# A decoder layer on eight cores: fillers at other places, four LSTM steps ahead instead of five, another order of the maxima and of the expert biases

## The diff under test

Five LSTM steps ahead of the loop become four, so the loop takes one more and the second half's preparation (tables `PREP_*`, with `P` one larger) stands up to one round later. Ahead of the loop, `fill(2)` becomes `fill(3)`, one more filler is put behind the turn of the normed rows, and the third LSTM step goes behind the first query. In the loop, `turn_max` goes from ahead of a tile's scores to behind them and `spread_max` from behind to ahead; a filler stands in rounds 13, 14, 15 and 16 instead of 13 and 15. At the end two fillers are dropped, and the biases and the turn of the second half's rows stand between the experts. The one late piece of the context's split stays in the round where it was.

```diff
--- before.py
+++ after.py
@@ -47,7 +47,7 @@
 FIRST = 4
 END = SLOTS + WEIGH_LAG
 
-AHEAD = 5
+AHEAD = 4
 PAIRED = 8
 BATCHED = 6
 END_SUMS = 3
@@ -194,12 +194,12 @@
 
 
 
-        PREP_PE = {(P, 0): "head", (P + 5, 2): "attend", (P + 8, 1): "turn", **{(P + 10 + n, 0): n for n in range(4)}}
-        PREP_ACT = {(P, 2): "sigma", (P + 1, 2): "precision", (P + 3, 2): "square", (P + 4, 2): "weights", (P + 5, 0): "squares", (P + 8, 2): "turned",
-                    **{(P + 10 + n, 2): n for n in range(4)}}
+        PREP_PE = {(P, 0): "head", (P + 5, 2): "attend", (P + 8, 2): "turn", **{(P + 9 + n, 2): n for n in range(4)}}
+        PREP_ACT = {(P, 2): "sigma", (P + 1, 2): "precision", (P + 3, 2): "square", (P + 4, 2): "weights", (P + 5, 0): "squares", (P + 9, 0): "turned",
+                    **{(P + 10 + n, 0): n for n in range(4)}}
         PREP_DVE = {(P + 1, 0): "heads", (P + 1, 2): "shift", (P + 2, 0): "scan", (P + 3, 0): "difference",
                     (P + 4, 0): "argument", (P + 6, 0): "norm", (P + 6, 2): "add", (P + 6, 3): "stats", (P + 7, 0): "moments",
-                    (P + 7, 1): "variance", (P + 8, 0): "scale", **{(P + 11 + n, 1): n for n in range(4)}}
+                    (P + 7, 1): "variance", (P + 8, 0): "scale", **{(P + 10 + n, 1): n for n in range(4)}}
         PREP_POOL = {P + 6: "norm", P + 7: "power", P + 8: "bias"}
         BESIDE_ADD = {P + 2: ("mu_step", 7), P + 3: ("apart", 2), P + 4: ("gauss_arg", 2)}
         FFN_PE = {**{(F + n, 2): ("project", n) for n in range(4)}, (F + 8, 0): ("turn", 0), (F + 9, 2): ("logits", 0), (F + 13, 2): ("choose", 0), (F + 15, 2): ("bias", 0)}
@@ -212,9 +212,9 @@
         TABLES_AT = {2 + n: n for n in range(7)}
         SPLIT_AT = {(7 + 2 * n if n < 8 else 14 + n): n for n in range(PIECES * B)}
         SPLIT_LATE = [n for t, n in SPLIT_AT.items() if t > T[0] - 2]
-        LATE_SPLITS = 2
-
-        FILLED_ROUNDS = (13, 15)
+        LATE_SPLITS = {2 * n + 2: late for n, late in enumerate(SPLIT_LATE)}
+
+        FILLED_ROUNDS = (13, 14, 15, 16)
 
 
         SUMS_AT = {CH * (n + 1) + WEIGH_LAG + 1: n for n in range(UNITS - 2)}
@@ -677,20 +677,20 @@
                     input_part(T[0], S, (2, 3))
                 if t in FOLD_AT:
                     fold(FOLD_AT[t])
+            pe.wait_ge(s["rows_done"], 1)
             prepare(0, "head")
             lstm_step(T[0])
-            pe.wait_ge(s["rows_done"], 1)
-            fill(2, WARM_BANK[0])
+            fill(3, WARM_BANK[0])
             lstm_step(T[0] + 1)
             prepare(0, "attend")
             fill(7, WARM_BANK[0])
             prepare(0, "turn")
+            fill(1, WARM_BANK[1])
+            prepare(0, 0)
             lstm_step(T[0] + 2)
-            prepare(0, 0)
-            lstm_step(T[0] + 3)
             prepare(0, 1)
             prepare(0, 2)
-            lstm_step(T[0] + 4)
+            lstm_step(T[0] + 3)
             prepare(0, 3)
 
             def beside(k, place):
@@ -704,12 +704,12 @@
                 if k in STEP_AT:
                     lstm_step(STEP_AT[k])
                 beside(k, 0)
+                if j == 2 and 0 < n <= UNITS:
+                    spread_max(n - 1)
+                if k < SLOTS:
+                    scores(k)
                 if j == 1 and 0 < n <= UNITS:
                     turn_max(n - 1)
-                if k < SLOTS:
-                    scores(k)
-                if j == 2 and 0 < n <= UNITS:
-                    spread_max(n - 1)
                 if k in FILLED_ROUNDS:
                     fill(1, WARM_BANK[1])
                 beside(k, 1)
@@ -727,19 +727,18 @@
             expert_bias(0)
             for n in range(4):
                 project(1, n)
-            for e in range(1, E):
-                expert(0, e)
+
+            expert(0, 1)
+            expert(0, 2)
             expert_bias(1)
-            need(pe, "recip_copied", UNITS - SENT)
-            fill(1, EXPERT_BANK[1][2])
+            turn_tokens("3", xn3, 1, FFN_BANK)
+            expert(0, 3)
             expert_bias(2)
-            turn_tokens("3", xn3, 1, FFN_BANK)
-            need(pe, "u_taken", UNITS)
-            fill(1, EXPERT_BANK[1][3])
-            expert_bias(3)
             logits(1)
             for e in range(E):
                 expert(1, e)
+                if e == 0:
+                    expert_bias(3)
                 if e == 1:
                     turn_hidden(0)
             output(0)
@@ -866,15 +865,13 @@
             gates(t + 1)
             cell_tanh(t + 1)
             prepare(0, "turned")
+            prepare(0, 0)
             gates(t + 2)
             cell_tanh(t + 2)
-            prepare(0, 0)
+            prepare(0, 1)
+            prepare(0, 2)
             gates(t + 3)
             cell_tanh(t + 3)
-            prepare(0, 1)
-            prepare(0, 2)
-            gates(t + 4)
-            cell_tanh(t + 4)
             prepare(0, 3)
 
             def beside(k, place):
@@ -904,9 +901,8 @@
                 if k in STEP_AT and len(COPIES[k]) < 2:
                     cell_tanh(STEP_AT[k])
                 beside(k, 1)
-                if k == LATE_SPLITS:
-                    for n in SPLIT_LATE:
-                        split_hi(n)
+                if k in LATE_SPLITS:
+                    split_hi(LATE_SPLITS[k])
                 if 0 <= k - EXP_LAG < SLOTS:
                     exponential(k - EXP_LAG)
                 beside(k, 2)
@@ -1267,14 +1263,12 @@
             for step in ("add", "stats", "moments", "variance", "scale"):
                 prepare(0, step)
             cell_update(t + 2)
+            prepare(0, 0)
             state(t + 2)
+            prepare(0, 1)
             cell_update(t + 3)
-            prepare(0, 0)
+            prepare(0, 2)
             state(t + 3)
-            prepare(0, 1)
-            cell_update(t + 4)
-            prepare(0, 2)
-            state(t + 4)
             prepare(0, 3)
 
             def beside(k, place):
@@ -1312,9 +1306,8 @@
                 beside(k, 3)
                 if k - 8 in SUMS_AT:
                     take_u(SUMS_AT[k - 8])
-                if k == LATE_SPLITS + 1:
-                    for n in SPLIT_LATE:
-                        split_lo(n)
+                if k - 1 in LATE_SPLITS:
+                    split_lo(LATE_SPLITS[k - 1])
             for j in range(LAST_POOL + 1, CH):
                 if j == CH - 2:
                     invert_sums(UNITS - 2)
```

## The program it belongs to

```python
# x: (32, 56, 128), ctx: (32, 1500, 128)
n = layernorm(x)
hs = lstm(n)                                   # 56 steps, hidden size 20
mu_w = relu(hs @ W_mu.T + b_mu); sigma = sigmoid(hs @ W_sig.T + b_sig)
mu[j] = mu_w[j, 0] * mu[j-1] + mu_w[j, 1] / s + mu_w[j, 2] * (j + 1) / s
w = exp(-(i / (j + 1) - mu)**2 / (2 * sigma**2)), 0 for i > j; w /= norm(w)
x = x + w @ n
q = layernorm(x) @ WQ; k, v = ctx @ WK, ctx @ WV           # 16 heads of 64
x = x + softmax(q @ k.T / 8) @ v @ WO + bO
t = layernorm(x); e = argmax(t @ W_router)
h = gelu(t @ W1[e] + b1[e])
x = x + layernorm(h @ Wo + bo + t) * gamma + beta
```

## The kernel as it stood

| what | value |
|---|---|
| median of 3 runs | 274.51 us |
| the profiled execution's own time | 274.54 us |
| its span on the slowest core, core 0 | 272.8 us |
| spans of cores 1 to 7 | 260.3, 267.3, 263.4, 262.1, 262.3, 267.3, 267.0 us |
| mean granted clock of cores 0, 1, 2, 4 | 0.969, 1.000, 0.991, 0.989 |
| TensorE busy on core 0 | 249.5 us (91%), weight loads 174.5 us |
| VectorE, ScalarE, GpSimd busy on core 0 | 186.9, 143.3, 106.7 us |
| chain that ended last: TensorE, VectorE, ScalarE | 81%, 9%, 3% |

### Its profile

How to read it: one execution, slowest core, us unless ns; L and a number is a source line. 1 busy time by engine, 2 the same in 40 slices (tenths; PEclk the granted TensorE clock), 3 DMA queues, 4 the chain that set the end, 5 groups by cost and what they waited for, 6 DMA issues and landing times.

```text
span 272.8 us, 4368 instructions; the slowest of 8 cores (260.3 to 272.8 us)
## 1 busy us (share of the span) xinstructions
PE 249.5 (91%) x1399; PEld 174.5 (64%) x1402; DVE 186.9 (69%) x534; ACT 143.3 (53%) x364; POOL 106.7 (39%) x128
## 2 busy tenths in 40 slices
PE   1789993898989999999999999999998999999993
PEld 1457882577756667677687777666765666457552
DVE  2566566533585588889877977787559977983445
ACT  3244555223463466678566767776446676821032
POOL 6200000010000155457756667677446668840201
PEclk9999999999995599999999999999999999999979
DMA  4995337410000000011001020020010001000000
GB/s 111 255 323 170 103 104 212 124 34 0 1 2 0 0 2 2 1 15 19 1 4 30 0 28 7 0 33 0 2 28 8 1 3 37 0 0 1 2 0 17
DMA packets 14300, 11.48 MB, mean 42 GB/s; under 512 B 1424, under 2 KB 13248, under 8 KB 14277
## 3 DMA queue, kind: packets, MB, share of 16 engines
q1 hardware_dynamic: 14277, 11.20, 15.9%
HBM read 11.07 MB, written 0.13 MB: 41 GB/s over the span
## 4 chain that ended last, share of the span: by engine, by line
PE 81%; DVE 9%; issue 4%; ACT 3%; DMA 1%; POOL 1%; SPq 0%; DVEq 0%; POOLq 0%; ACTq 0%
PE ps L570 25%; PE ps L535 24%; PE ps L454 6%; PE ps L510 4%; PE ps L464 3%; PE ps L621 3%; PE ps L600 3%; PE ps L583 2%; PE ps L465 2%; PE ps L475 1%; PE ps L549 1%; DVE ring L1120 1%; PE ps L487 1%; PE ps L557 1%; ACT cell_t L766 1%
## 5 line engine op out<-in xcount | busy, mean ns | idle before, releaser
L412 POOL TENSOR_TENSOR prob_sum<-prob_sum,ring 125x416 f32<-125x416 f32 (+1 forms) x74 | 84.2, 1138 | 40.8 <-ACT ring L819 22.4
L570 PE MATMUL ps<-ring,ctx_nat 125*128 125x416 f32 (+1 forms) x192 | 87.8, 550 | 0.3 <-ACT ring L819 0.3
L815 ACT ACTIVATE ring<-ps 125x416 f32<-125x416 f32 (+1 forms) x96 | 51.7, 540 | 32.0 <-DVE run_max L1105 22.3
L1120 DVE TENSOR_TENSOR ring<-ring,ps 125x480 f32<-125x480 f32 (+2 forms) x113 | 60.5, 546 | 0.0
L819 ACT ACTIVATE ring<-ring 125x416 f32<-125x416 f32 (+1 forms) x96 | 54.5, 572 | 4.9 <-DVE ring L1120 4.9
L535 PE MATMUL ps<-q_hi,ctxT_hi 128*125 128x416 f32 (+1 forms) x96 | 56.1, 585 | 0.9 <-DVE q_lo L1082 0.9
L1105 DVE TENSOR_TENSOR run_max<-run_max,ps 125x480 f32<-125x480 f32 (+2 forms) x77 | 45.2, 586 | 6.9 <-PE ps L535 5.8
L570 PEld LDWEIGHTS ps<-ring,ctx_nat 125*128 125x128 f32 x192 | 36.0, 192 | 9.5 <-issue 5.1
L535 PE MATMUL ps<-q_lo,ctxT_hi 128*125 128x416 f32 (+1 forms) x96 | 37.0, 385 | 0.0
L535 PE MATMUL ps<-q_hi,ctxT_lo 128*125 128x416 f32 (+1 forms) x96 | 36.9, 385 | 0.0
L454 PEld LDWEIGHTS ps<-lstm_h,whh 22*20 22x20 f32 x448 | 17.5, 106 | 29.0 <-DVE lstm_h L1012 21.8
(11 more groups left out here) (149 smaller groups left out, 294.3 us busy)
## 6 DMA issues: line engine op xcount, KB each, us to landing
ctx_nat<-ctx SPq DMA_DIRECT2D x4, 750.0 KB
ring<-ctxT SPq DMA_DIRECT2D x2, 750.0 KB, 8.9
w_sb<-w SPq DMA_DIRECT2D x1, 1024.0 KB, 13.2
sum_recip<-recip_mem SPq DMA_DIRECT2D x4, 208.0 KB, 3.5
ctx_nat<-ctxT SPq DMA_DIRECT2D x1, 750.0 KB, 10.7
u_sum<-ctxT SPq DMA_DIRECT2D x1, 750.0 KB, 13.2
ring<-wqT SPq DMA_DIRECT2D x1, 512.0 KB, 4.4
ring<-wkT SPq DMA_DIRECT2D x1, 512.0 KB, 6.3
```

The lines of the kernel that those rows point to most:

```text
L412: g.tensor_tensor(summed, kept(c - 1) if j == 1 else summed, kept(c), ALU.add).then_inc(s["prob_added"], 1)
L570: mm(u_ps(n), ctx_nat[unit(n)[1]][0:CR, j, :], kept(c), start=(j == 0), stop=(j == CH - 1)).then_inc(s["weighted"], 1)
L815: a(kept(c), score_ps(c), ACT.Copy).then_inc(s["copied"], 1)
L1120: m = v.tensor_tensor(kept(c)[:, cols], kept(c)[:, cols], ps[0:CR, max_ps(n), cols], ALU.subtract)
```

## On the chip

The edit saved 3.3% of the run time.

The changed kernel takes 265.2 us (265.16 and 265.37 in two executions) against 274.57 us before. The ratio is 0.9665, with a 95% interval of 0.9637 to 0.9694: 3.4% faster. Three more executions took 275.4 to 277.2 us, two cores or more of a die being at a granted clock of 0.94 to 0.95; such slow executions occur with most kernels here and stay out of all ratios. On a second chip, where the kernel before took 284.4 and 284.9 us, the changed kernel took 274.3 us, 3.6% less.

The account below looks back on a forecast made before the run. TensorE was taken as the bound, with the slowest core's clock deciding the time. 274.5 - 4.9 - 0.5 - 1.0 + 0.8 + 0.7 was summed to about 268.6 us, taken as 268.0; range 262.5 to 274.3 us.

Parts of the forecast that it names:

- The difference between the cores is a matter of the clock, and the time is that of the slowest: Whole kernel: 12.5 us between core 0 (272.8 us) and core 1 (260.3 us) come from the slowest core's clock.
- The start gives only 0.5 us, since a core that misses the rise again sets the time: Ahead of the loop: 0.5 us gained as the LSTM step leaves the path; a core may still rise late.
- every core rises early: Start of the kernel: should every core reach full speed early, the time is 6 us less than the sum.
- The scores ahead of the turn and the fillers remove the second drop, 4.9 us: First turn of maxima: tile 13's scores cover about 0.8 of 1.28 us waiting; with fillers in four rounds, 4.9 us gained.
- The loop's fillers and closer spreads cost 1.5 us: In the loop: two more fillers cost 0.8 us, and closer spreads wait some 0.1 us in each of seven units.
- The end gives 1.0 us: At the end: two fillers of 0.38 us go and the biases fill waits, 1 us gained.

## Review

### Why the prediction was right in its direction and 2.8 us too high

The main cause of the gain: all eight cores now reach TensorE's full speed at 57 to 59 us, and none loses it behind the first turn of the maxima. A kernel on eight cores takes the time of its slowest core, and before the change four of the eight ran at 1.2 GHz instead of 2.4 GHz until 71 us or later. The slowest of them lost 6.0 us that way, 4.9 us more in a fall from 83 to 95.5 us, and 1.6 us in one among the experts (0.50 from 259.7 to 263.1 us). With the one filler behind the turn taken out of the changed kernel, four cores were late again and the time went from 265.2 to 269.5 us (ratio to before 0.9665 and 0.989, intervals 0.9637 to 0.9694 and 0.977 to 1.000).

The forecast's sum has a slip: its own terms, 274.5 - 4.9 - 0.5 - 1.0 + 0.8 + 0.7, give 269.6 us and not 268.6. So the terms missed the measured 265.2 us by 4.4 us, and that the stated 268.0 us came nearer is in part luck. With what was measured for each term, 6.0 us for the start, 4.9 us for the second fall, 2.0 us for the end, 1.4 us of cost in the loop and 1.4 us for the new slowest core's fall at 63.9 us, the sum is 264.4 us; 0.8 us stays unexplained.

- *The difference between the cores is a matter of the clock, and the time is that of the slowest.* Right. The spans were 260.3 to 272.8 us and are 261.7 to 263.4 us, with the median time down by 9.3 us and the slowest span by 9.4 us.
- *The start gives only 0.5 us, since a core that misses the rise again sets the time.* This is the step that failed. The forecast took the one more filler as a small lengthening of a block that half of the cores had missed. In the profiles of five kernels without the whole new start (before, the start's fillers alone, the loop's part alone, the end's part alone, and all but the filler behind the turn) 20 of 40 cores rose at 71 us or later; in the four profiles of kernels with it none of 32 did. The runs point to two pieces that are needed together. The filler closes a hole of 0.35 us between the turned rows and their query. The LSTM step leaves its place ahead of that query: with the start's fillers alone and the step there, 3 of 8 cores still rose late and the time was not seen to move (ratio 1.007, 0.985 to 1.029); with the step alone put back there in the changed kernel, 2 of 8 missed the rise at 57 us and had it by 62 us. The step's part rests on these five cores and was not shown in the time. The term was worth the full 6 us that the forecast had given to the case "every core rises early". On core 5, the slowest of after, 4.2 us of it show at the first turn (81.20 to 76.99 us), as that turn now stands behind three scores matmuls and the core lost its clock once from 63.9 to 67.3 us.
- *The scores ahead of the turn and the fillers remove the second drop, 4.9 us.* Right. The wait at the first turn went from 1.28 to 0.56 us, and the slowest core's lead over that of before grew from 4.2 to 9.9 us between the first turn and the second spread. Of these 5.7 us, 0.8 us is the new order, which brings turn and spread closer on a core at full speed too (22.64 and 21.85 us); 4.9 us is the clock. Over all profiles, 20 of 40 cores fell behind the first turn with the old order, for up to 17 us, and 3 of 40 with the new one, for 3.6 us at most. The order, the shorter wait and the two fillers were changed together, so which of them keeps the clock was not shown. It is not only late cores that fall: with the start as changed and the loop as before, cores that had risen by 58 us fell between 76.2 and 77.8 us, and one of them ended 5.9 us behind its neighbour that had not fallen.
- *The loop's fillers and closer spreads cost 1.5 us.* Right in size, and in part by luck: with the loop's part alone, a core at full speed throughout needed 261.7 us instead of 260.3 us, 1.4 us. The fillers are 0.8 us of it as forecast. The 0.1 us of waiting in each of seven units is not there: only the first spread waits, for 0.25 us. What the other 0.6 us is was not shown.
- *The end gives 1.0 us.* Too small for the slowest core, and it lacks the larger half. From the first expert to the last group of matmuls a core at full speed went from 17.18 to 16.80 us, 0.4 us; the slowest core went from 18.82 to 16.82 us, 2.0 us, since it also lost a fall of the clock at 259.7 us. With the old end 11 of 32 cores fell among the experts, with the new one none of 48. With the end's part alone the ratio was 0.995 (0.992 to 0.999).

Both large terms are needed. The start's fillers alone and the loop's part alone each left the time where it was within their intervals, 1.007 (0.985 to 1.029) and 0.999 (0.994 to 1.004), because the slowest of eight cores sets the time as long as one core still meets a loss.

The Trainium skill, "TensorE: Matmul & The Clock Gate", section "What's actually happening", says that the period over which the clock gate judges activity runs freely and does not start with the kernel. The traces are in keeping with this, though they do not test it: in the profile before, cores 0 and 1 started the seven fillers at 53.18 and 53.12 us and ran the same instructions, and one had full speed at 56.5 us, the other at 71.8 us. On that reading the rise is a draw of each core, and the new start is what wins the draw on every core; no run here shows it as such.

What is not settled: why a run of matmuls keeps a core at half speed for so long. Core 0 of before was busy without a pause that its timeline shows from 53.2 to 65.8 us, with fillers, queries and LSTM steps, and did not rise until 71.8 us. Which of these matmuls help the rise, and how much, was not measured by itself.

### What to carry to other kernels

Look at the spans and the granted clock of every core before anything else: where equal work ends 12 us apart, ask for the slowest core's clock first, and a change that costs every core 1.5 us can still gain 9 us. Date the rise of the clock on each core by equal matmuls, not by the mean granted clock alone: a core that rose late ended at 267.3 us with 0.991. Then make the stretch around the rise one block without holes; a single filler in a hole of 0.35 us decided over 6 us on half of the cores. Judge a piece of such a change by how many cores lose the clock and where, not only by the time, since the slowest core hides a piece that works until the last of the losses is gone.

### What the runs showed of the hardware that was not expected

The granted clock reads 1.00 ahead of the first rise, although TensorE runs at half speed there. On a core that missed the rise at 57 us, with the LSTM step ahead of the first query, the row of 57.2 to 61.0 us gives 1.00 while 24 query matmuls took 5.11 us instead of 2.92 us:

```profile
57.20:61.00 3.80, 3.80 (x18) 3.80 (x19) 0.88 (x4) 0.91 (x4) 0.00 (x0) 1.00 0.01 4
```

A chip's clock differs from another's by more than the change is worth: the same kernel before took 274.6 us on one chip and 284.4 and 284.9 us on another, and the changed kernel 265.2 and 274.3 us. On the slower one TensorE is not granted full speed in the middle of the loop although it is busy all the time. Stretches of core 7 with the whole start alone:

```profile
140.00:160.00 20.00, 20.00 (x75) 14.21 (x74) 14.32 (x26) 13.09 (x27) 11.81 (x11) 0.81 0.08 11
160.00:180.00 20.00, 20.00 (x73) 13.95 (x72) 13.78 (x24) 11.80 (x23) 11.11 (x10) 0.81 0.06 3
```

The Trainium skill, "TensorE: Matmul & The Clock Gate", section "Seeing it yourself", tells of a peak-current limit that takes a whole die to 13/16 of the clock once three of its four cores run dense matmuls. These rows agree in size, 0.81, but the extent is another. In every profile here the stretches of 0.81 come in pairs of cores, 0 and 1, 2 and 3, 4 and 5, 6 and 7, at the same times to 0.2 us or so. In this one they stand on cores 0 and 1 and not on cores 2 and 3 of the same die, which were as busy. Core 0, then core 2:

```profile
137.00:152.00 15.00, 15.00 (x59) 10.68 (x58) 10.30 (x20) 9.41 (x19) 8.93 (x9) 0.81 0.04 4
```

```profile
137.00:152.00 15.00, 14.92 (x75) 11.16 (x75) 12.87 (x24) 11.20 (x24) 8.64 (x8) 1.00 0.11 14
```

The faster chip has it too: in the profile before, cores 4 and 5 were granted 0.81 from 246.5 us to their end and the six others were not, and in the changed kernel's profile no core was. More fillers would not help against it, as the engine is busy through these stretches already.
